# A decoder layer in fp32: drain and tail reordered on ScalarE, VectorE and TensorE, the last two tiles handled singly, the first projection by token halves

## The edit

At the start the two halves of x are transposed into bank_v and bank_x, and head 0's q and k are projected by halves of the tokens, the first half as soon as it is split. In the tail ScalarE does the last heads' vals_hi and probs_hi before conv 10 and 11; TensorE does conv 10 ahead of an output product and conv 13 ahead of the last column sums; VectorE interleaves the sum and layernorm of x3's first half with the second half's gating products; the bias is added by VectorE, no longer by GpSimd; the last two tiles are normalised, transposed, split, multiplied, summed and stored one by one, each in banks of its own. There are 2 in place of 5 warming matmuls at the start's end, and 4 and 2 in place of 8 and 3 in the tail.

```diff
+        xT_bank = [[bank_v, bank_x], bank_qk]
+        tile_bank = {2: bank_qk[1], 3: bank_o[0]}
+        tile_lin = {2: bank_c, 3: bank_o[1]}
...
+            def store_last():                                    # SyncE
+                for n, tiles in enumerate((slice(0, 2), slice(2, 3), slice(3, 4))):
+                    sp.wait_ge(tail_y, n + 1)
+                    sp.dma_start(out_dram[LAST, :, tiles], y[:, tiles]).then_inc(y_free, 16)
...
                     for s in range(2):                           # GpSimd, tail
                         power(k, g - 1, s)
-                pool.wait_ge(ln_ready[2], 2 * g)
-                for s in range(2):
-                    add_bias("tail", g, s)
...
                 exps(g, -1)                                      # ScalarE, tail
+                vals_high(g, -2)
+                probs_high(g, -1)
                 read_conv(10)
                 read_conv(11)
-                vals_high(g, -2)
-                probs_high(g, -1)
                 read_conv(12)
                 read_ln2(0, bank_s)
+                read_conv(13)
                 vals_high_last()
-                read_conv(13)
                 read_conv(14)
                 read_conv(15)
                 read_ln2(1, bank_c)
                 ln3_high(0, bank_qk[0])
-                ln3_high(1, bank_qk[1])
+                for b in (2, 3):
+                    act.wait_ge(tail_ln3, b)
+                    nc.scalar.activation(ln3_hi[:, :, b * P:(b + 1) * P],
+                                         tile_bank[b][:, 0:KC * P].rearrange("p (c t) -> p c t", c=KC),
+                                         ACT.Copy).then_inc(tail_hi, 1)
...
+                def normalise_tile(b):                           # VectorE, tail
+                    dve.wait_ge(ln_rstd[2], 2 * g)
+                    nc.vector.tensor_scalar(ln[:, b], x2[:, b], mv[:, 2, b, 0:1], rstd[:, 2, b:b + 1],
+                                            ALU.subtract, ALU.mult).then_inc(ln_ready[2], 1)
+
+                def bias_y(s):
+                    if s == 0:
+                        dve.wait_ge(y_free, 32 * (g - 1) + 16)
+                    dve.wait_ge(tail_x3, s + 1)
+                    nc.vector.tensor_tensor(y[:, 2 * s:2 * s + 2], x2[:, 2 * s:2 * s + 2],
+                                            bias_sb[...].to_broadcast([P, 2, DM]), ALU.add).then_inc(y_biased, 1)
...
                 gates(0, (3, 4, 5))
-                gates(1, (0, 1, 2, 3, 4, 5))
+                gates(1, (0, 1))
                 sum_x3(0, bank_v)
                 x3_moments_tail(0)
+                gates(1, (2,))
                 ln_normalise(2, g - 1, x2, 0)
+                gates(1, (3, 4, 5))
+                ln3_low((0, 1), bank_qk[0])
+                bias_y(0)
                 sum_x3(1, bank_x)
                 x3_moments_tail(1)
-                ln3_low(0)
-                ln_normalise(2, g - 1, x2, 1)
-                sum_y(0, bank_s)
-                ln3_low(1)
-                sum_y(1, bank_c)
+                bias_y(1)
+                normalise_tile(2)
+                normalise_tile(3)
+                sum_y((0, 1), bank_s)
+                ln3_low((2,), tile_bank[2])
+                ln3_low((3,), tile_bank[3])
+                sum_y((2,), tile_lin[2])
+                sum_y((3,), tile_lin[3])
...
+            def project_first_half():                            # TensorE; project_qk does the other half
+                pe.wait_ge(w_ready, 1)
+                pe.wait_ge(xT_ready, 1)
+                t = slice(0, 2 * P)
+                for m in range(2):
+                    for c in range(KC):
+                        three(bank_qk[m][:, t], w_hi[:, 0, m, c], w_lo[:, 0, m, c], xT_hi[:, c, t], xT_lo[:, c, t],
+                              c == 0, False)
...
                 column_sums(g, -2)                               # TensorE, tail
+                late_conv(10)
                 output_product("tail", g, -3)
-                late_conv(10)
                 late_conv(11)
                 late_conv(12)
                 pe.wait_ge(probs_ready, END)
                 turn_ln2(0, bank_s)
+                late_conv(13)
                 column_sums(g, -1)
-                late_conv(13)
                 late_conv(14)
                 late_conv(15)
                 output_product("tail", g, -2)
                 output_product("tail", g, -1)
                 pe.wait_ge(tail_conv_read, CH - LATE)
-                sums(0, (0, 1), bank_v)
+                sums(0, (0, 1, 2), bank_v)
                 pe.wait_ge(vals_ready, END)
                 turn_ln2(1, bank_c)
-                sums(0, (2, 3, 4, 5), bank_v)
-                sums(1, (0, 1, 2, 3, 4, 5), bank_x)
-                turn_ln3(0, bank_qk[0])
-                warm(8)
-                turn_ln3(1, bank_qk[1])
-                last_linear(0, bank_s)
-                warm(3, bank_c)
-                last_linear(1, bank_c)
+                sums(0, (3, 4, 5), bank_v)
+                sums(1, (0, 1, 2), bank_x)
+                turn_ln3()
+                sums(1, (3, 4, 5), bank_x)
+                pe.wait_ge(tail_lo, 1)
+                linear(0, bank_s).then_inc(tail_lin, 1)
+                warm(4, bank_c)
+                pe.wait_ge(x2_summed, 2 * g)
+                turn_tile(2)
+                turn_tile(3)
+                warm(2, bank_c)
+                linear_tile(2)
+                linear_tile(3)
 
             pe.wait_ge(consts_ready, 4)
             transpose_next_x(0, (12, 3))
-            warm(5)
+            warm(2)
+            project_first_half()
             group("first", 0, False)
```

More of the change, by code:

```diff
@@ L335, in store_y @@
                 for s in range(2):
[L336 to L339, removed]
+                    sp.wait_ge(x_read, bank_turn(kind, g, ("lin", s)))
                     sp.dma_start(out_dram[p, :, 2 * s:2 * s + 2], y[:, 2 * s:2 * s + 2]).then_inc(y_free, 16)
+            def store_last():
+                for n, tiles in enumerate((slice(0, 2), slice(2, 3), slice(3, 4))):
+                    sp.wait_ge(tail_y, n + 1)
+                    sp.dma_start(out_dram[LAST, :, tiles], y[:, tiles]).then_inc(y_free, 16)
             def toeplitz_part(n):
@@ L406, in _ @@
             group("last", LAST, True)
-            store_y("tail", GROUPS)
-            sp.wait_ge(y_free, 32 * GROUPS + 16)
+            store_last()
+            sp.wait_ge(y_free, 32 * GROUPS + 32)
         @block.gpsimd
@@ L455, in add_bias @@
                     pool.wait_ge(y_free, 32 * (g - 1) + 16)
-                if kind != "tail":
-                    pool.wait_ge(x_read, bank_turn(kind, g, ("back", s)))
+                pool.wait_ge(x_read, bank_turn(kind, g, ("back", s)))
                 nc.gpsimd.tensor_tensor(y[:, 2 * s:2 * s + 2], x2[:, 2 * s:2 * s + 2],
@@ L527, in xT_high @@
                     nc.scalar.activation(xT_hi[:, :, 2 * s * P:(2 * s + 2) * P],
-                                         bank_qk[s][:, :].rearrange("p (c t) -> p c t", c=KC),
+                                         xT_bank[g > 0][s][:, :].rearrange("p (c t) -> p c t", c=KC),
                                          ACT.Copy).then_inc(xT_hi_ready, 1)
@@ L709, in xT_low @@
                     dve.wait_ge(xT_hi_ready, 2 * g + s + 1)
-                    nc.vector.tensor_tensor(xT_lo[:, :, t], bank_qk[s][:, :].rearrange("p (c t) -> p c t", c=KC),
+                    nc.vector.tensor_tensor(xT_lo[:, :, t], xT_bank[g > 0][s][:, :].rearrange("p (c t) -> p c t", c=KC),
                                             xT_hi[:, :, t].bitcast(F32), ALU.subtract).then_inc(xT_ready, 1)
@@ L923, in gates, with ln3_low, sum_y @@
                         gate_rows(p, piece).then_inc(tail_rows[p], 1)
[L925 to L935, removed]
+                def ln3_low(tiles, src):
+                    columns = slice(tiles[0] * P, (tiles[-1] + 1) * P)
+                    dve.wait_ge(tail_hi, max(tiles[0], 1))
+                    nc.vector.tensor_tensor(ln3_lo[:, :, columns],
+                                            src[:, 0:KC * len(tiles) * P].rearrange("p (c t) -> p c t", c=KC),
+                                            ln3_hi[:, :, columns].bitcast(F32), ALU.subtract).then_inc(tail_lo, 1)
+                def normalise_tile(b):
[7 more added lines that the diff above has]
+                    nc.vector.tensor_tensor(y[:, 2 * s:2 * s + 2], x2[:, 2 * s:2 * s + 2],
+                                            bias_sb[:, :].rearrange("p (b n) -> p b n", b=1).to_broadcast([P, 2, DM]),
+                                            ALU.add).then_inc(y_biased, 1)
+                def sum_y(tiles, src):
+                    dve.wait_ge(y_biased, 2 * (g - 1) + tiles[0] // 2 + 1)
+                    dve.wait_ge(tail_lin, max(tiles[0], 1))
+                    t = y[:, tiles[0]:tiles[-1] + 1].rearrange("p b n -> p (b n)")
+                    nc.vector.tensor_tensor(t, src[:, 0:len(tiles) * DM], t, ALU.add).then_inc(tail_y, 1)
```

(30 more changed lines are left out.)

## The program it belongs to

```python
x = x + attention(layernorm(x))                 # 16 heads of 128, softmax over keys
#   values[q] = v[q] * sum_k probs[q, k]        # 'bhqk,bhkd->bhkd': column sums of probs times v
x = x + gated_conv(ctx, ctx, layernorm(x))      # per channel group of 8: causal convolution over 256
#   kv[i,j] = k[i]*v[j];  out[j] = sum_i (conv(kv[i,j], ssm) + D*kv[i,j]) * q[i]
x = x + layernorm(x) @ binarised(weight).T + bias
```

## Where the time went without the edit

| | us |
|---|---|
| median of three runs | 557.8 |
| the profiled execution's own time | 557.7 |
| its span in the trace | 555.9 |
| TensorE busy, of the span | 545.8 (98%) |
| VectorE busy | 385.8 (69%) |
| ScalarE busy | 326.4 (59%) |
| GpSimd busy | 135.4 (24%) |
| share of TensorE in the chain that ended last | 93% |

### Its profile

One profiled execution on the slowest core, in us unless ns is written; L12 is line 12 of the kernel. 1 busy time (PEld: TensorE's weight loads), 2 busy tenths in 40 slices (PEclk: granted clock), 3 DMA queues, 4 the chain that ended last, 5 costly groups with the idle time before them and its releaser, 6 DMA issues.

```text
span 555.9 us, 9826 instructions
## 1 busy us (share of the span) xinstructions
PE 545.8 (98%) x3463; PEld 489.8 (88%) x3463; DVE 385.8 (69%) x726; ACT 326.4 (59%) x955; POOL 135.4 (24%) x201
## 2 busy tenths in 40 slices
PE   8999999999999999999999999999999999999895
PEld 6888888889888888899988888899898889999895
DVE  5588666663768987645576898665466799663784
ACT  3777776665566656556566665646657665646500
POOL 4433395341000005323010003523000001632012
PEclk9999999999999999999999999999999999999999
DMA  7898473213212322124221232214122224142001
GB/s 249 285 348 331 148 222 116 77 39 114 62 54 76 114 77 77 39 86 143 76 75 47 69 115 77 75 40 152 40 75 77 77 58 138 37 146 81 2 1 38
DMA packets 46545, 57.70 MB, mean 104 GB/s; under 512 B 3456, under 2 KB 31520, under 8 KB 46368
## 3 DMA queue, kind: packets, MB, share of 16 engines
q1 hardware_dynamic: 46496, 57.07, 32.0%
HBM read 46.55 MB, written 12.61 MB: 106 GB/s over the span
## 4 chain that ended last, share of the span: by engine, by line
PE 93%; DVE 4%; issue 1%; ACT 1%; POOL 1%; DVEq 0%; POOLq 0%; ACTq 0%
PE bank_s L1071 10%; PE bank_q L1002 5%; PE bank_q L1000 5%; PE bank_v L1002 5%; PE bank_v L1000 5%; PE bank_q L1001 5%; PE bank_o L1000 5%; PE bank_v L1001 5%; PE bank_o L1002 5%; PE bank_o L1001 5%; PE bank_k L1000 5%; PE bank_k L1002 5%; PE bank_k L1001 5%; PE bank_x L1149 3%; PE bank_c L1080 3%; PE bank_c L1082 3%
## 5 line engine op out<-in xcount | busy, mean ns | idle before, releaser
L449 POOL TENSOR_TENSOR shared<-ctx_T 128x256 f32<-128x256 f32 (+7 forms) x128 | 67.4, 561 | 230.5 <-DVE ln L770 161.7
L543 ACT ACTIVATE probs<-bank_s,neg_max 128x128 f32<-128x128 f32 x256 | 90.7, 369 | 53.3 <-DVE neg_max L715 53.2
L739 DVE TENSOR_TENSOR v_sb<-bank_c,v_sb 128x512 f32<-128x512 f32 x64 | 44.2, 690 | 61.2 <-PE bank_c L1082 60.0
L731 DVE TENSOR_TENSOR probs_lo<-probs,probs_hi 128x512 fp32r<-128x512 f32 x64 | 51.1, 798 | 36.7 <-ACT probs_hi L551 36.6
L1000 PE MATMUL bank_o<-wo_hi,vals_hi 128*128 128x256 f32 x252 | 71.1, 282 | 0.5 <-DVE vals_lo L743 0.5
L1002 PE MATMUL bank_o<-wo_hi,vals_lo 128*128 128x256 f32 x252 | 70.6, 280 | 0.0
L1001 PE MATMUL bank_o<-wo_lo,vals_hi 128*128 128x256 f32 x252 | 70.6, 280 | 0.0
L1071 PEld LDWEIGHTS bank_s<-arena 128*128 128x128 f32 x512 | 65.3, 191 | 3.0
L1071 PE MATMUL bank_s<-arena 128*128 128x128 f32 x512 | 67.4, 274 | 0.0
L561 ACT ACTIVATE vals_hi<-v_sb 128x512 fp32r<-128x512 f32 x63 | 39.7, 630 | 47.1 <-DVE v_sb L739 47.1
L715 DVE TENSOR_REDUCE neg_max<-bank_s 128x4 f32<-128x512 f32 x64 | 44.1, 689 | 31.7 <-PE bank_s L1071 30.7
(11 more groups left out here) (178 smaller groups left out, 1272.1 us busy)
## 6 DMA issues: line engine op xcount, KB each, us to landing
w_hi<-split_weights SPq DMA_DIRECT2D x52, 256.0 KB, 2.6
w_lo<-split_weights SPq DMA_DIRECT2D x52, 256.0 KB, 2.9
w_raw<-in_L_attn_w_qkv SPq DMA_DIRECT2D x32, 128.0 KB, 3.4
split_weights<-w_hi SPq DMA_DIRECT2D x16, 256.0 KB, 3.0
split_weights<-w_lo SPq DMA_DIRECT2D x16, 256.0 KB, 3.8
arena<-in_x SPq DMA_DIRECT2D x8, 256.0 KB, 4.2
shared<-in_L_attn_w_qkv SPq DMA_DIRECT2D x8, 256.0 KB, 4.3
shared<-in_L_attn_w_o SPq DMA_DIRECT2D x8, 256.0 KB, 5.0
```

The costliest lines, as they stand in the source:

```text
L449: last = nc.gpsimd.tensor_tensor(o, k_i, k_j, ALU.mult)
L543: last = nc.scalar.activation(probs[:, b], bank_s[:, b * SEQ:(b + 1) * SEQ], ACT.Exp, bias=neg_max[:, h % 2, b:b + 1], accum_out=row_sum[: ...
L731: nc.vector.tensor_tensor(probs_lo[:, h % 2], probs[:, :, :], probs_hi[:, h % 2].bitcast(F32), ALU.subtract).then_inc(probs_lo_ready, 1)
L739: nc.vector.tensor_tensor(v, bank_c[:, :], v, ALU.mult).then_inc(vals_ready, 1)
```

## Measured

Run time went down by 0.85%.

The changed kernel takes 553.02 us (median of four runs, 552.95 to 553.52), beside 557.83 us for the kernel before: 4.8 us less, a ratio of 0.9915 with a 95% interval of 0.9901 to 0.9929. In the trace the span fell from 555.9 to 551.2 us, 4.7 us.

The account below looks back on a forecast made before the run. TensorE bounds the kernel until the gating sums end, then a chain of single small steps. Gains 0.95 + 1.25 + 2.8 + 0.3 = 5.3 us give 552.5 us; with 0.3 us held back, 552.8 us, range 551.6 to 554.6.

Parts of the forecast that it names:

- The start: First projection by token halves begins at about 8.95 us, not 9.94, and the head start is kept: 0.95 us.
- the same columns take the same time in halves: At the start, projecting by token halves takes no longer for the same columns, so the earlier beginning is kept.
- Drain and gating: After the last heads, 1.8 of 2.2 us TensorE idle time closes, ln3's transpose takes back 0.55: gating sums end 1.25 earlier.
- VectorE, with x3's first half in between, stays just ahead of the sums: In the gating stretch, VectorE stays just ahead of TensorE's gating sums despite the x3 work placed between.
- The end: From the sum of x3's second half to the last sum's end: 6.8 us in place of 9.6, 2.8 less.
- The store: At the kernel's end, a smaller last store gives perhaps 0.3 us more.
- The fear that fewer warming matmuls would cost clock: Early in the first group the clock grant may fall to its lower level, costing 6 us: about 558.8 us.
- hand-offs: Small uncounted hand-offs may keep 0.3 us of the summed gain, moving the forecast from 552.5 to 552.8 us.

## Afterwards

### Why the prediction was right, and where its sizes were off

The main cause: the change took away waits at both ends of a program in which TensorE is otherwise busy 99% of the time. Measured in the traces, the 4.7 us are: start 0.7, drain and gating sums 2.3, less 1.0 for the work on x3's first half put in among the last sums, the chain of the end (from the sum of x3's second half to the last sum of y) 2.3 (9.62 to 7.32 us), and the smaller last store 0.4. The first two alone, put into the kernel before, took it from 557.73 to 554.69 us; in its drain and gating TensorE's idle time fell from 2.23 to 0.18 us.

- The start, with the first projection done by halves of the tokens, was forecast at 0.95 us and gave 0.7. It did begin early (9.10 us, not 9.94, where 8.95 was forecast), and nothing later took it back. The step that the same columns take the same time in halves was off by 0.1 us: q and k took 2.84 us whole and 2.94 us in halves. The first x also arrived 0.13 us later (3.62 against 3.49 us), which the change doesn't touch.
- Drain and gating were forecast at 1.8 us closed, 0.55 taken back by the transposes of ln3, 1.25 net; the net was 1.3. Both terms were too small and the errors met, which is luck: the new order is worth 2.3 us, since TensorE's waits close almost wholly, and what was put in the midst of the last sums costs 1.0 us. The step that failed is that VectorE, with x3's first half in between, stays just ahead of the sums. TensorE waited for its normalisation and then for its next gating product, which ended at 538.78 us, 0.05 us before the sums went on. VectorE had itself stood 0.58 us for GpSimd's rstd (the reciprocal root of the variance), which took 1.18 us there in place of 0.69. With the transposes behind all sums, and x3's first half behind all gating products, the sums ended 1.0 us earlier and the kernel took 552.46 us, 0.56 us less than the change. How much of the 1.0 us is the transposes' own and how much VectorE's lateness, no run separates.
- The end was forecast at 6.8 us and took 7.32. The forecast gives the 6.8 us as one count without its steps. The largest part of the miss that the runs show is the bias moved from GpSimd to VectorE, which isn't free: between the moments (mean and variance) and the normalisation it runs beside GpSimd's rstd and makes that 1.06 us long in place of 0.69. With this bias behind the last two splits the chain took 6.93 us and the kernel 552.72 us (median of four runs; 552.61 for three of them, the fourth having a delay of 1.1 us that arose at 22 us, far from the edit). The last 0.1 us stays open.
- What made the end shorter is two things that need each other: single tiles, and the first linear ahead of the last transposes. The chain took 9.62 us before, 8.77 with that linear alone moved ahead (the new start and drain order left it at 9.64), 8.61 with the bias on VectorE and x3's first half early as well but the last tiles in a pair, 9.22 with single tiles but the linear late, and 7.32 with all. So single tiles brought 1.3 us where the linear was early, and together with the bias and the early first half only 0.4 us where it was late. VectorE's list runs in order, and a split behind a late sum waits with it: with the linear late VectorE waited 2.01 us for it, with the first tile's split behind. In whole times, the late linear gave 555.97 us (1.1 us of that is the delay at 22 us), the pair cost 1.7 us (554.68 us, 0.4 of it the larger store), and the linear moved alone was worth 0.8 us; there GpSimd's bias ended the wait. How much the bias's move is worth with single tiles wasn't tried.
- The store was forecast at 0.3 us and gave 0.4.
- The fear that fewer warming matmuls would cost clock didn't come true: the grant is 1.00, TensorE's upper level of 2.4 GHz, in the start, drain, gating and end stretches, with 8 in place of 16 warming matmuls beyond the unchanged ones, and from 10 to 60 us TensorE was busy without a break at 1.00. The Trainium skill, "TensorE: Matmul & The Clock Gate", section "Part 1: The HAM clock gate", says that activity releases the throttle; the trace agrees as far as it goes, since none of these stretches shows the lower level.

The forecast's terms add up to 5.3 us and the traces show 4.7: 0.2 short at the start, 0.5 at the end, 0.1 more at the store. Half of the difference had been held back for hand-offs, so 552.8 us came close to 553.02.

### What to carry to other kernels

Where one engine is busy nearly all the time, look for its idle tenths at the ends, and ask of each wait which instruction stood in front of the awaited one in some engine's list: a line moved was worth 0.8 to 1.9 us here, with no work removed. Split the last units so that copy, split and product of one overlap with those of the next, but only with the order that lets them start. Don't put work for later in front of what a full engine needs next, on that engine or on the one that feeds it (1.0 us paid, 0.4 back), and don't put an operation of VectorE with two SBUF inputs beside GpSimd's link of the chain.

### What the hardware showed unexpectedly

VectorE and GpSimd hold each other up, and in these traces the one that starts second pays. GpSimd's rstd on 128x2 elements takes 0.69 us beside a VectorE subtraction with one input in PSUM, and 1.06 to 1.18 us beside VectorE operations with two SBUF inputs (the bias, the gating products). The last rstd in the kernel before, then in the change; VectorE began 0.17 us earlier in both:

```profile
545.73 0.68 DVE L928 TENSOR_TENSOR ln_lo<-bank_q,ln_hi 128x512 fp32r<-128x512 f32 x1
545.90 0.69 POOL L430 TENSOR_TENSOR rstd<-veps,minus_half 128x2 f32<-128x2 f32 x1 [4.06 <-DVE veps L692]
```

```profile
543.74 0.68 DVE L948 TENSOR_TENSOR w_raw<-x,bias_sb 128x512 f32<-128x512 f32 x1
543.91 1.06 POOL L437 TENSOR_TENSOR rstd<-veps,minus_half 128x2 f32<-128x2 f32 x1 [6.58 <-DVE veps L699]
```

The Trainium skill, "GPSIMD Engine Reference", section "Key points", says that GpSimd shares its SBUF interfaces with VectorE, with contention where a VectorE instruction has two SBUF inputs or runs in a 2-port mode; the trace agrees, and adds the prices.

It also explains a delay of 1.1 us in two of the traces. Timeline near 22 us, the change first, then the kernel with the linear behind the transposes (the same program up to there):

```profile
22.27 0.70 DVE L738 TENSOR_TENSOR probs_lo<-probs,probs_hi 128x512 fp32r<-128x512 f32 x1 [1.63 <-ACT probs_hi L554]
...
22.50 1.62 POOL L432 TENSOR_TENSOR w_lo<-w_raw,w_hi 128x512 fp32r<-128x512 f32 x1
```

```profile
22.44 1.28 POOL L432 TENSOR_TENSOR w_lo<-w_raw,w_hi 128x512 fp32r<-128x512 f32 x1
22.51 1.76 DVE L738 TENSOR_TENSOR probs_lo<-probs,probs_hi 128x512 fp32r<-128x512 f32 x1 [1.63 <-ACT probs_hi L554]
...
24.33 0.49 PE L1125 MATMUL bank_c<-probs_hi,one_r 128*128 128x512 f32 x1 [0.82 <-DVE probs_lo L738]
```

In the change VectorE came first by 0.23 us and lost nothing, and GpSimd's subtraction took 1.62 us. In the other GpSimd came first by 0.07 us and took 1.28 us, VectorE's subtraction took 1.76 us, and TensorE waited 0.82 us for it. The head before the last is 1.1 us late in that trace (its row maximum starts at 510.57, not 509.45 us). Of this case's eight traces, VectorE is first in six, by 0.13 to 0.46 us, and TensorE doesn't wait there; GpSimd is first in two, the one above and the highest run of the kernel with the bias behind the last splits (by 0.30 us), and both have the delay. That runs without a trace differ by 1.1 us for this reason is inferred, not shown.
